# A graph layer over an 8192 x 8192 matrix: TensorE takes mask and product matmuls of two steps at a time, from step 192 on

## The chip, the cores and the metric

The kernel runs on one core of a Trainium2 chip. The metric is the device time of one execution in microseconds (us). The program has one instruction stream for each engine: TensorE (PE, with its weight loads as PEld), VectorE (DVE), ScalarE (ACT), GpSimd (POOL) and SyncE (SP). They run side by side and wait for each other through semaphores.

## The reference

x is 8192 x 64, adj is 8192 x 8192 in fp32, symmetric in its pattern, with few non-zero entries. In short:

```python
Ax = adj @ x
x1 = layernorm(x + 1.0 - 0.1 * x - 0.01 * sum(x * Ax, axis=1))
A  = adj - diag(adj)
plus, minus = (A > 0) @ x1, (A < 0) @ x1              # sums over neighbours
edge = gru(concat(plus, minus), x1)                   # 64-wide gates
att  = softmax(where(A > 0, e_plus, where(A < 0, e_minus, -9e15)), axis=1)
node = gru((att * A) @ (x1 @ W_gat), x1)              # e_plus depends on the row alone
out  = layernorm(x1 + diag(adj) * edge + diag(adj) * node)
```

So each row block of 512 rows needs three large products: adj with x, then A with x1, and the 0/1 mask of A with x1, besides a count of the entries.

## The kernel before

adj does not fit on the chip, so it is streamed. A **unit** is a row block k (512 rows) by a window w (2048 columns): 4 MB, loaded by four DMAs of 1 MB into one of three regions of the tile `ring`. A unit has four **steps** of 512 columns. There are 416 steps in two visits:

- First visit, steps 0 to 255: row block k = 0 to 15, 16 steps each. A step is FIRST (adj with x, and the count of the signs) where x1 of that window isn't known yet, and BOTH (adj with x and x1 at once, mask with x1, count) where it is. Blocks 12 to 15 (steps 192 to 255) have 4 FIRST steps and then 12 BOTH steps each.
- Second visit, steps 256 to 415: the windows that are still missing for x1, as SECOND steps (adj with x1, mask with x1). The blocks come in the order k = 0, 12, 1, 13, 2, 14, 3, 15, 4, 8, 5, 9, 6, 10, 7, 11. I number them i = 0 to 15 in that order.

What each engine does for step n, in order of n:

- VectorE turns the step's four chunks in place (L979), as soon as its unit has landed.
- ScalarE makes the mask, `mask[:, n % 2]` or `signs[n % 2]` (L575, L572), and for BOTH a second pass for the signs (L581). There are two mask buffers, so the mask of step n first waits until TensorE has used that of step n - 2 (`s_masked`).
- TensorE has two routines. `products(step)` multiplies the turned chunks: L782 for BOTH, L789 for FIRST, L793 for SECOND, the latter two as pairs of 64-column matmuls that lie side by side. `masked(step)` multiplies the mask: L810 with x1, and L821 for the count in four 32-column tiles. I write **P(n)** and **M(n)** for them. Every fp32 matmul shows as two passes in the trace, so four products are "x8".

For each block of the second visit a **chain** of small work follows, the two GRU cells and the norm. It is spread over the loop by step number: the chain of block i has a number c (273, 283, 293, ... 423, ten steps apart), and each of its parts stands on its engine behind the work of step c + something. TensorE: logits at c+3 (L866), turn_h at c+4 (L828), spread c+7 (L885), gate_of_h c+8 (L892), gates_r_in c+9 (L901 to L905), gate_z c+10 (L910, L911), turn_back c+15 (L917). ScalarE: lows c+1 (L630, L631), rows_of_h c+2 (L621), exps c+6, keep_turned_h c+7, keep_gate_of_h c+10, reset_gate c+11 (L656), update_gate c+12 (L663), candidate c+13 (L670). VectorE: add_sums c+5 (L1056, L1058), softmax c+7, probability c+9, scale c+11, reset c+14 (L1112, L1116), state_part c+16 (L1122), read_back c+19. GpSimd: add_saved c+5 (L442), and more that matters less. Chains overlap: where chain c is at c+1, the chain before it is at its own +11.

Each engine takes its list in order; nothing is reordered at run time. Two waits in `products` and `turn_h` matter below. The accumulator banks alternate between blocks, so a block's first products wait until the sums of two blocks before have been read by add_sums (`s_sums`). And turn_h writes the bank that the state_part of the chain before it reads (`s_state_part`). For even i up to 12 the first step of block i + 2 is just c + 3 of chain i; for odd i it is c + 5 or c + 9.

The count of the last first-visit block is closed by outer_sums (L851, L854) four steps after the block, and VectorE's norm of the last window waits for it (L1002, L1013 and on).

Of the kernel before, what the change touches and what calls it, by code (L numbers as in the profile page):

```python
# [731 lines left out]
def tensor_program(pe, v):  # L732
    nc, plan, ps = v["nc"], v["plan"], v["ps"]
# [22 lines left out]
    def columns(step, i):  # L756
        return ring[:, step.unit.region, :, Q * (CPS * step.m + i):Q * (CPS * step.m + i + 1)]

    def products(step):

        n, block = step.n, step.block
        bank, other = block.number % 2, 2 + block.number % 2
        pe.wait_ge(v["s_turned"], n + 1)
        if n == 0:
            pe.wait_ge(v["s_weights_kept"], 13)
        if step.opens and block.number >= 2:
            back = block.number - 2
            if back < plan.K:
                pe.wait_ge(v["s_weighed"], 2 * (back + 1))
                if back >= 4:  # L770
                    pe.wait_ge(v["s_partials_saved"], 2 * (back - 3))
            else:
                pe.wait_ge(v["s_sums"], 2 * (back - plan.K + 1))
        if step.m == 0 and step.kind != SECOND:
            pe.wait_ge(v["s_x"][step.w], 16 * G)
        if step.m == 0 and step.kind != FIRST:
            pe.wait_ge(v["s_h_ready"], step.w + 1)
        end = n == block.end
        for i in range(CPS):
            c, rhs = CPW * step.w + CPS * step.m + i, columns(step, i)  # L780
            if step.kind == BOTH and not (step.opens_masked and i == 0):
                last = mm(ps[:, bank, :], both[:, c, :], rhs, start=False, stop=end and i == CPS - 1,  # L782
                          skip_group_check=True)
            elif step.kind == BOTH:
                mm(ps[LO, bank, :], xh[:, c, 0, :], rhs, start=False, stop=False, skip_group_check=True)
                last = mm(ps[HI, bank, :], xh[:, c, 1, :], rhs, start=True, stop=False, skip_group_check=True)
            elif step.kind == FIRST:
                o = ps[LO, bank, :] if i % 2 == 0 else ps[HI, other, :]
                last = mm(o, xh[:, c, 0, :], rhs, start=step.opens and i < 2, stop=end and i >= CPS - 2,  # L789
                          skip_group_check=True)  # L790
            else:
                o = ps[LO, bank, :] if i % 2 == 0 else ps[HI, bank, :]
                last = mm(o, xh[:, c, 1, :], rhs, start=step.opens and i < 2, stop=end and i >= CPS - 2,  # L793
                          skip_group_check=True)
        last.then_inc(v["s_products"], 1)

    def masked(step):

        n, block = step.n, step.block
        end = n == block.end  # L800
        pe.wait_ge(v["s_masks"], n + 1)
        if step.kind != FIRST:
            if step.opens_masked and step.kind == BOTH and block.k >= 5:
                pe.wait_ge(v["s_partials_saved"], 2 * (block.k - 4))
            if step.m == 0:
                pe.wait_ge(v["s_h_low"], step.w + 1)
            bank = MASKED if step.kind == BOTH else 2 + block.number % 2
            for i in range(CPS):
                c = CPW * step.w + CPS * step.m + i
                last = mm(ps[:, bank, :], parts[:, c, :], v["mask"][:, n % 2, i, :],  # L810
                          start=step.opens_masked and i == 0, stop=end and i == CPS - 1, skip_group_check=True)
        if step.kind != SECOND:
            if step.opens and block.k:
                pe.wait_ge(v["s_count_kept"], block.k)
            elif step.opens:
                pe.wait_ge(v["s_ones32_made"], 1)
            for i in range(CPS):
                marks = v["signs"][n % 2][:, i, :]
                if step.kind == BOTH:
                    marks = v["mask"][:, n % 2, i, :].bitcast(BF16)[:, 1::2]  # L820
                last = mm(ps[Q * i:Q * i + Q, COUNTS, :], v["ones32"][:, :], marks, start=step.opens, stop=end,  # L821
                          skip_group_check=True, tile_position=(0, Q * i))
        last.then_inc(v["s_masked"], 1)
# [8 lines left out]
    def turn_x(block):  # L832
        pe.wait_ge(v["s_rows_x_loaded"][block.k % 2], 16 * (block.k // 2 + 1))
        if block.k:
            pe.wait_ge(v["s_x_turned_kept"], block.k)
        turn_rows(v["xn"][:, block.k % 2, :, :], TURN).then_inc(v["s_x_turned"], 1)

    def outer_sums(block):

        k, g = block.k, block.k % 4  # L840
        pe.wait_ge(v["s_count_kept"], k + 1)
        pe.wait_ge(v["s_weighed"], 2 * (k + 1))
        if k:
            pe.wait_ge(v["s_counts_read"], k)
        else:
            pe.wait_ge(v["s_pick_made"], 3 + G)
            pe.wait_ge(v["s_consts"], 1)
        if k >= 4:
            pe.wait_ge(v["s_cfactor"], k // 4)
        for a in range(4):  # L850
            mm(ps[:, SMALL, CPW + a:CPW + a + 1], v["count"][:, P * a:P * a + P], v["pick4"][:, :],  # L851
               start=True, stop=True, skip_group_check=True)
        for c in range(CPW):
            last = mm(ps[Q * g:Q * g + Q, SMALL, c:c + 1], v["weighed"][:, Q * c:Q * c + Q], v["one"][:, :],  # L854
                      start=True, stop=True, skip_group_check=True, tile_position=(0, Q * g))
        last.then_inc(v["s_outer"], 1)

    def logits(block):
        pe.wait_ge(v["s_sums"], 2 * (block.i + 1))
        if block.i:  # L860
            pe.wait_ge(v["s_tanh_z"], block.i)
        else:
            pe.wait_ge(v["s_cfactor"], plan.W)
            pe.wait_ge(v["s_counts_read"], plan.K)
        for a in range(4):
            last = mm(ps[:, GATE_HN, a:a + 1], v["sums"][LO, P * a:P * a + P], v["va"][LO, 0, 0:1],  # L866
                      start=True, stop=True, skip_group_check=True)
        last.then_inc(v["s_logits_out"], 1)

    def turn_h(block):  # L870
        pe.wait_ge(v["s_h_rows"], 4 * (block.i + 1))
        if block.i:
            pe.wait_ge(v["s_state_part"], block.i)
        else:
            pe.wait_ge(v["s_x_turned_kept"], plan.K)
        turn_rows(v["xn"][:, block.i % 2, :, :], STATE).then_inc(v["s_h_turned"], 1)
# [31 lines left out]
    def gate_z(block):  # L908
        pe.wait_ge(v["s_h_part"], block.i + 1)
        mm(ps[LO, GATE_Z, :], v["w_edge"][:, 1, :], v["sums"][:, :], start=True, stop=True, skip_group_check=True)  # L910
        mm(ps[HI, GATE_Z, :], v["w_node"][:, 1, :], v["wsum"], start=True, stop=True,  # L911
           skip_group_check=True).then_inc(v["s_gate_z"], 1)

    def turn_back(block):
        pe.wait_ge(v["s_state"], block.i + 1)
        for a in range(4):
            last = mm(ps[:, BACK, D * a:D * a + D], v["state"][:, P * a:P * a + P], v["two"][:, :],  # L917
                      start=True, stop=True, skip_group_check=True)
        last.then_inc(v["s_turned_back"], 1)

    def missed():
# [2 lines left out]
        mm(ps[0:1, 2, 0:plan.K], v["one"][:, :], v["seen_k"][:, 0, :], start=True, stop=True,  # L924
           skip_group_check=True).then_inc(v["s_missed"], 1)

    for n in range(plan.tail):
        if 1 <= n <= plan.total:
            masked(plan.steps[n - 1])
        if n < plan.total:  # L930
            products(plan.steps[n])
        if block := plan.by_first.get(n - 1):
            turn_x(block)
        if block := plan.by_end.get(n - 4):
            outer_sums(block)
        if block := plan.by_chain.get(n - 15):
            turn_back(block)
        if block := plan.by_chain.get(n - 10):
            gate_z(block)
        if block := plan.by_chain.get(n - 3):  # L940
            logits(block)
        if block := plan.by_chain.get(n - 4):
            turn_h(block)
        if block := plan.by_chain.get(n - 7):
            spread(block)
        if block := plan.by_chain.get(n - 8):
            gate_of_h(block)
        if block := plan.by_chain.get(n - 9):
            gates_r_in(block)
        if n == plan.chains[-1].chain + 11:  # L950
            missed()
# [722 lines left out]
```

## Time and profile before

| | before |
|---|---|
| median of 3 runs | 1634.13 us |
| lowest, highest | 1629.86, 1638.35 us |
| the profiled execution | 1628.44 us, its span 1626.7 us |
| PE, ACT, DVE, POOL busy | 1499.4, 1149.4, 1103.4, 222.1 us |
| step 192 issued, step 256 issued | 695.4, 977.6 us |
| last mask products of step 415 end | 1571.2 us |

The span is from the first to the last instruction. The three runs lie within 8.5 us of each other, and the profiled execution is a little faster than all three. Busy time of PE is that of overlapping, pipelined matmuls; whether PE waits is seen better from the start times of its instructions.

### The profile page before, as it was taken

How to read it: one execution, taken by the hardware profiler on the slowest of the kernel's cores; microseconds unless marked ns; L12 is line 12 of the kernel's file. 1: busy time of each engine (PE TensorE's matmuls, PEld its weight loads, DVE VectorE, ACT ScalarE, POOL GpSimd, SP SyncE). 2: the span in 40 equal slices, each digit the busy share in tenths (PEclk: the TensorE clock that was granted, in tenths of full speed). 3: DMA queues.
4: the chain of work that ended last, by engine and by line, in shares of the span. 5: the costliest groups of instructions: out<-in, count | busy, mean ns of one | idle time of the engine just before them, and what ended most of it. 6: DMA issues, size and time to landing. Idle time of an engine off the chain costs nothing.

```text
span 1626.7 us, 18816 instructions
## 1 busy us (share of the span) xinstructions
PE 1499.4 (92%) x7182; PEld 630.2 (39%) x7182; DVE 1103.4 (68%) x802; ACT 1149.4 (71%) x1307; POOL 222.1 (14%) x301
## 2 busy tenths in 40 slices
PE   0888988999989999999999998999999999999984
PEld 0222222334334444444444443444444444444432
DVE  2487878776785665675645538887777777878742
ACT  0776767787867987878878875776676777666660
POOL 3000000000010000010000000012233242333243
PEclk9999999999999999999999999999999999999995
DMA  9999999999987988967867867988888888998800
GB/s 270 267 367 367 368 363 327 314 331 337 325 285 238 316 274 264 309 230 235 279 228 238 271 207 251 344 292 287 300 292 271 288 297 282 298 301 270 268 20 8
DMA packets 240270, 450.46 MB, mean 277 GB/s; under 512 B 24496, under 2 KB 24512, under 8 KB 240176
## 3 DMA queue, kind: packets, MB, share of 16 engines
q1 hardware_dynamic: 122256, 219.20, 41.8%
q10 hardware_dynamic: 114048, 219.17, 40.2%
q0 software_dynamic: 3872, 10.85, 2.2%
q8 instruction: 58, 0.95, 0.2%
q14 instruction: 36, 0.29, 0.1%
HBM read 443.94 MB, written 5.24 MB: 276 GB/s over the span
## 4 chain that ended last, share of the span: by engine, by line
PE 71%; DMA 13%; DVE 5%; ACTq 3%; issue 3%; POOL 2%; ACT 1%; POOLq 0%; SPq 0%; DVEq 0%
PE ps L782 21%; PE ps L793 16%; PE ps L810 15%; DMA ring<-in_adj 13%; PE ps L789 7%; DVE ring L979 4%; PE ps L821 3%; ACTq L308 2%; PE ps L828 1%; ACTq L299 1%; PE ps L917 1%; PE ps L892 1%; PE ps L866 1%; PE ps L904 1%; PE ps L885 1%
## 5 line engine op out<-in xcount | busy, mean ns | idle before, releaser
L979 DVE STREAM_TRANSPOSE ring<-ring 128x2048 f32<-128x2048 f32 x416 | 934.6, 2285 | 183.7 <-DMA ring<-in_adj 144.4
L575 ACT ACTIVATE mask<-ring 128x2048 fp32r<-128x2048 uint32 x256 | 488.6, 1909 | 238.9 <-PE ps L810 151.1
L572 ACT ACTIVATE signs<-ring 128x2048 bf16<-128x2048 f32 x160 | 305.5, 1910 | 108.4 <-DVE ring L979 79.1
L789 PE MATMUL ps<-ring,xh 128*64 128x512 f32 x1280 | 320.7, 623 | 32.6 <-DVE ring L979 30.1
L782 PE MATMUL ps<-ring,xh 128*128 128x512 f32 x744 | 346.6, 608 | 0.0
L810 PE MATMUL ps<-mask,parts 128*128 128x512 f32 x1024 | 334.1, 448 | 0.4
L793 PE MATMUL ps<-ring,xh 128*64 128x512 f32 x1280 | 311.6, 608 | 6.1 <-DVE ring L979 4.5
L810 PEld LDWEIGHTS ps<-mask,parts 128*128 128x128 f32 x1024 | 180.2, 188 | 158.1 <-issue 105.9
L782 PEld LDWEIGHTS ps<-ring,xh 128*128 128x128 f32 x744 | 134.0, 190 | 162.6 <-issue 161.4
L581 ACT ACTIVATE junk<-ring 128x2048 bf16<-128x2048 f32 x96 | 181.9, 1894 | 0.0
L789 PEld LDWEIGHTS ps<-ring,xh 128*64 128x64 f32 x1280 | 79.3, 139 | 167.3 <-issue 117.3
L793 PEld LDWEIGHTS ps<-ring,xh 128*64 128x64 f32 x1280 | 78.0, 136 | 156.5 <-issue 145.9
L988 DVE TENSOR_TENSOR weighed<-ps,xT 64x512 f32<-64x512 f32 x32 | 21.9, 684 | 138.9 <-PE ps L782 138.4
L383 POOL DMA_DIRECT2D xn<-in_x x16 | 12.3, 774 | 683.9 <-PE ps L828 683.9
L821 PE MATMUL ps<-signs,ones 128*32 128x512 bf16 x640 | 66.2, 395 | 4.8 <-ACT count L597 2.8
L821 PEld LDWEIGHTS ps<-signs,ones 128*32 128x32 bf16 x640 | 17.7, 93 | 119.2 <-ACT signs L572 77.7
L1112 DVE SCALAR_TENSOR_TENSOR xh<-xh 128x512 f32<-128x512 f32 x16 | 15.4, 964 | 62.8 <-ACT xh L656 62.8
L575 ACT ACTIVATION_READ_ACCUMULATOR mask<-ring 128x1 f32 x256 | 47.7, 186 | 0.0
L421 POOL TENSOR_TENSOR ring<-ring,not_ident 128x512 f32<-128x512 f32 x16 | 20.5, 1280 | 177.3 <-DMA ring<-in_adj 177.3
L821 PE MATMUL ps<-mask,ones 128*32 128x512 bf16 x384 | 39.3, 399 | 0.0
L828 PEld LDWEIGHTS ps<-ident,xn 128*64 128x64 f32 x512 | 30.8, 140 | 17.8 <-issue 17.8
L828 PE MATMUL ps<-ident,xn 128*64 128x128 f32 x512 | 34.4, 278 | 0.0
(160 smaller groups left out, 912.5 us busy)
## 6 DMA issues: line engine op xcount, KB each, us to landing
ring<-in_adj SPq DMA_DIRECT2D x208, 1024.0 KB, 13.0
ring<-in_adj ACTq DMA_DIRECT2D x208, 1024.0 KB, 13.7
partial_sums<-sav POOLq DMA_DIRECT2D x12, 256.0 KB, 7.1
sav<-partial_sums POOLq DMA_DIRECT2D x12, 256.0 KB, 4.6
xn<-in_x POOLq DMA_DIRECT2D x16, 128.0 KB, 6.5
out<-yo POOLq DMA_DIRECT2D x16, 128.0 KB, 5.9
xh<-in_x SPq DMA_DIRECT2D x8, 128.0 KB, 19.1
xh<-in_x ACTq DMA_DIRECT2D x8, 128.0 KB, 19.9
```

The costliest lines, as they stand in the source:

```text
L308: eng.dma_start(v["xh"][Q * g:Q * g + Q, CPW * w:CPW * w + CPW, 0, :], v["x"][WIN * w + BANK * g:WIN * w + BANK * g + BANK, :].rearrange(" ...
L572: sc.activation(v["signs"][n % 2][:, :, :].rearrange(chunked, i=Q), at, ACT.Sign, accum_out=v["sign_sum"][:, column:column + 1]).then_inc( ...
L575: sc.activation(v["mask"][:, n % 2, :, :].rearrange(chunked, i=Q), at.bitcast(U32), ACT.Sign, accum_out=v["seen"][:, column:column + 1]).t ...
L581: sc.activation(v["junk"][:, :].rearrange("p (f c i) -> p f c i", f=RB, i=Q), at, ACT.Sign, accum_out=v["sign_sum"][:, column:column + 1]) ...
L782: last = mm(ps[:, bank, :], both[:, c, :], rhs, start=False, stop=end and i == CPS - 1, skip_group_check=True)
L789: last = mm(o, xh[:, c, 0, :], rhs, start=step.opens and i < 2, stop=end and i >= CPS - 2, skip_group_check=True)
L793: last = mm(o, xh[:, c, 1, :], rhs, start=step.opens and i < 2, stop=end and i >= CPS - 2, skip_group_check=True)
L810: last = mm(ps[:, bank, :], parts[:, c, :], v["mask"][:, n % 2, i, :], start=step.opens_masked and i == 0, stop=end and i == CPS - 1, skip ...
L821: last = mm(ps[Q * i:Q * i + Q, COUNTS, :], v["ones32"][:, :], marks, start=step.opens, stop=end, skip_group_check=True, tile_position=(0, ...
L828: last = mm(ps[half, bank, P * a:P * a + P], rows[:, a, :], ident[:], start=True, stop=True, skip_group_check=True)
L979: ve.transpose(square, square).then_inc(v["s_turned"], 1)
L988: ve.tensor_tensor(out=v["weighed"][half, :], in0=ps[half, o, :], in1=v["xT"][half, k % 2, :], op=ALU.mult).then_inc(v["s_weighed"], 1)
```

## The change

The loop of TensorE's program is written differently from step `in_pairs` = 192 on. No instruction is added or removed, on any engine, and no other engine's program is touched. Up to step 192 TensorE goes M(n-1), P(n), as before. From there on it goes, for every even n, M(n-2), M(n-1), P(n), P(n+1); for odd n it takes only the small parts (chains, turn_x, outer_sums) that stand at n.

```diff
+    in_pairs = plan.visit[3 * plan.K // 4].first
     for n in range(plan.tail):
-        if 1 <= n <= plan.total:
+        if n <= in_pairs:
+            if n:
+                masked(plan.steps[n - 1])
+            if n < in_pairs:
+                products(plan.steps[n])
+        if in_pairs < n <= plan.total and n % 2 == 0:
+            masked(plan.steps[n - 2])
             masked(plan.steps[n - 1])
-        if n < plan.total:
+        if in_pairs <= n < plan.total and n % 2 == 0:
             products(plan.steps[n])
+            products(plan.steps[n + 1])
         if block := plan.by_first.get(n - 1):
             turn_x(block)
```

TensorE's list in the second visit, around the number c of a chain (an odd step number): before, from the products of step c to those of step c+4.

```order
L793 MATMUL ps<-ring,xh 64x512 x4
L910 MATMUL ps<-sums,w_edge 64x512
L911 MATMUL ps<-xh,w_node 64x512
L810 MATMUL ps<-mask,parts 128x512 x4
L793 MATMUL ps<-ring,xh 64x512 x4
L810 MATMUL ps<-mask,parts 128x512 x4
L793 MATMUL ps<-ring,xh 64x512 x4
L810 MATMUL ps<-mask,parts 128x512 x4
L793 MATMUL ps<-ring,xh 64x512 x4
L866 MATMUL ps<-va,sums 128x1 x4
L810 MATMUL ps<-mask,parts 128x512 x4
L793 MATMUL ps<-ring,xh 64x512 x4
```

After the change, the same place, from gate_z to turn_h:

```order
L910 MATMUL ps<-sums,w_edge 64x512
L911 MATMUL ps<-xh,w_node 64x512
L810 MATMUL ps<-mask,parts 128x512 x8
L793 MATMUL ps<-ring,xh 64x512 x8
L810 MATMUL ps<-mask,parts 128x512 x8
L793 MATMUL ps<-ring,xh 64x512 x8
L866 MATMUL ps<-va,sums 128x1 x4
L828 MATMUL ps<-ident,xn 64x128 x8
L810 MATMUL ps<-mask,parts 128x512 x8
```

M(c-1) stood ahead of P(c) and gate_z (L910) and stands behind both now; between M(c-1) and P(c+3) there are two pairs of products and masks now (M(c-1), M(c), P(c+1), P(c+2), M(c+1), M(c+2)), where before there were also P(c) and gate_z. turn_h (L828) follows logits (L866) at once.

The same list at the start of row block 13 in the first visit, from the end of block 12 to the first BOTH step: before,

```order
L821 MATMUL ps<-mask,ones_64 32x512 x4
L789 MATMUL ps<-ring,xh 64x512 x4
L821 MATMUL ps<-signs_61,ones_64 32x512 x4
L789 MATMUL ps<-ring,xh 64x512 x4
L828 MATMUL ps<-ident,xn 64x128 x8
L821 MATMUL ps<-signs_62,ones_64 32x512 x4
L789 MATMUL ps<-ring,xh 64x512 x4
L821 MATMUL ps<-signs_61,ones_64 32x512 x4
L789 MATMUL ps<-ring,xh 64x512 x4
L851 MATMUL ps<-pick_67,count 128x1 x4
L854 MATMUL ps<-one,weighed 32x1 x16
L821 MATMUL ps<-signs_62,ones_64 32x512 x4
```

and after the change:

```order
L821 MATMUL ps<-mask,ones_64 32x512 x4
L789 MATMUL ps<-ring,xh 64x512 x8
L828 MATMUL ps<-ident,xn 64x128 x8
L821 MATMUL ps<-signs_61,ones_64 32x512 x4
L821 MATMUL ps<-signs_62,ones_64 32x512 x4
L789 MATMUL ps<-ring,xh 64x512 x8
L851 MATMUL ps<-pick_67,count 128x1 x4
L854 MATMUL ps<-one,weighed 32x1 x16
L821 MATMUL ps<-signs_61,ones_64 32x512 x4
L821 MATMUL ps<-signs_62,ones_64 32x512 x4
```

Counts and products of FIRST steps alternate in twos now, and outer_sums (L851, L854) stands one count earlier.

## Rows read from the trace of the kernel before

**Rows 1.** The page: busy time by engine, and the chain that ended last
```profile
PE 1499.4 (92%) x7182; PEld 630.2 (39%) x7182; DVE 1103.4 (68%) x802; ACT 1149.4 (71%) x1307; POOL 222.1 (14%) x301
...
PE 71%; DMA 13%; DVE 5%; ACTq 3%; issue 3%; POOL 2%; ACT 1%; POOLq 0%; SPq 0%; DVEq 0%
```

**Rows 2.** Busy time by stretch: PE, PEld, DVE, ACT, POOL, PE clock, DMA share, GB/s
```profile
985.00:1022.00 37.00, 32.11 (x160) 13.49 (x158) 30.64 (x25) 19.96 (x21) 2.92 (x1) 1.00 0.81 277
1073.40:1561.50 488.10, 487.09 (x2264) 213.28 (x2262) 372.47 (x350) 342.08 (x430) 146.45 (x189) 1.00 0.84 277
1561.50:1626.70 65.20, 34.99 (x158) 18.02 (x154) 20.53 (x48) 19.50 (x33) 28.88 (x38) 0.70 0.04 11
```

**Rows 3.** Timeline of PE, second visit, P(319) to spread: start, us, engine, line, operation
```profile
1206.72 1.94 PE L793 MATMUL ps<-ring,xh 128*64 128x512 f32 x8
1208.59 1.20 PE L810 MATMUL ps<-mask,parts 128*128 128x512 f32 x4
1209.72 1.94 PE L793 MATMUL ps<-ring,xh 128*64 128x512 f32 x8
1211.49 1.04 PE L885 MATMUL ps<-ident,prob 128*64 128x128 f32 x8
```

**Rows 4.** Timeline of PE in two cuts inside M(319): its second and third matmul
```profile
1208.93 0.40 PE L810 MATMUL ps<-mask,parts 128*128 128x512 f32 x1
...
1209.16 0.39 PE L810 MATMUL ps<-mask,parts 128*128 128x512 f32 x1
```

**Rows 5.** Timeline of all engines, chain i = 4, c = 313: M(312) to P(316)
```profile
1184.04 1.19 PE L810 MATMUL ps<-mask,parts 128*128 128x512 f32 x4
...
1185.33 1.91 ACT L575 ACTIVATE mask<-ring 128x2048 fp32r<-128x2048 uint32 x1 [2.13 <-PE ps L810]
...
1188.57 0.69 ACT L656 ACTIVATE xh<-ps,brz 128x512 f32<-128x512 f32 x1
...
1193.68 0.68 DVE L1058 TENSOR_TENSOR sums<-ps,lows 64x512 f32<-64x512 f32 x1
...
1195.00 1.94 PE L793 MATMUL ps<-ring,xh 128*64 128x512 f32 x8
```

**Rows 6.** Timeline of all engines, chain i = 5, c = 323: mask(324) to turn_h
```profile
1222.65 1.91 ACT L575 ACTIVATE mask<-ring 128x2048 fp32r<-128x2048 uint32 x1 [2.14 <-PE ps L810]
...
1226.02 1.27 POOL L442 TENSOR_TENSOR lows<-lows,sav 128x512 f32<-128x512 f32 x1 [3.52 <-ACT lows L631]
...
1226.60 1.23 DVE L1112 SCALAR_TENSOR_TENSOR xh<-xh 128x512 f32<-128x512 f32 x1 [5.39 <-ACT xh L656]
...
1231.54 0.68 DVE L1058 TENSOR_TENSOR sums<-ps,lows 64x512 f32<-64x512 f32 x1
...
1234.18 1.05 PE L866 MATMUL ps<-va,sums 64*128 64x1 f32 x8
1234.37 0.65 DVE L1122 TENSOR_TENSOR xh<-ps,xh 128x512 f32<-128x512 f32 x1
...
1238.06 1.04 PE L828 MATMUL ps<-ident,xn 128*64 128x128 f32 x16
```

**Rows 7.** Timeline of all engines, chain i = 10, c = 373: add_sums and P(376)
```profile
1418.60 0.68 DVE L1058 TENSOR_TENSOR sums<-ps,lows 64x512 f32<-64x512 f32 x1
...
1419.38 1.08 PE L793 MATMUL ps<-ring,xh 128*64 128x512 f32 x4
```

**Rows 8.** Timeline of all engines: VectorE behind outer_sums, and P(276)
```profile
990.65 0.16 DVE L1002 TENSOR_TENSOR cz<-ps,dsign 128x4 f32<-128x4 f32 x1 [4.41 <-PE ps L854]
...
1046.61 1.08 PE L793 MATMUL ps<-ring,xh 128*64 128x512 f32 x4 [1.46 <-issue]
```

**Rows 9.** Timeline of PE: FIRST step 208
```profile
765.93 1.94 PE L789 MATMUL ps<-ring,xh 128*64 128x512 f32 x8
767.79 0.40 PE L821 MATMUL ps<-signs,ones 128*32 128x512 bf16 x4
```

**Rows 10.** Timeline of PE: mask and count of BOTH step 230
```profile
861.22 1.50 PE L810 MATMUL ps<-mask,parts 128*128 128x512 f32 x4
862.65 0.41 PE L821 MATMUL ps<-mask,ones 128*32 128x512 bf16 x4
```

## The prediction

> **What bounds the kernel now.** I read the page first: TensorE is busy for 92% of the span and the chain that ended last runs through it for 71% [rows 1]. The table by stretch then says where. From 1073.4 to 1561.5 us, which is the second visit from its second chain to its last, TensorE is busy 487.1 of 488.1 us, with VectorE and ScalarE at some 75% [rows 2]. From 985 to 1022 us it is not (32.1 of 37 us): there VectorE is the limit, because the norm of the last window stands between its turns. The last 65.2 us are the latency of the last two chains. In the row blocks 12 to 15 of the first visit TensorE goes through its list without a gap again, with the exception of some waits at the head of a block.
>
> "Busy" hides what matters here, so I looked at start times. In the second visit P(319) starts at 1206.72, its mask work at 1208.59, and P(320) at 1209.72 [rows 3]. A step is 1.87 us of products and 1.13 us of mask work, 3.00 in all. Ten steps with the parts of a chain take 1222.65 - 1185.33 = 37.32 us, by the masks of steps 314 and 324 [rows 5, 6].
>
> The last view is the timeline of all engines around a chain. It shows a dependency loop that fits into this order with nearly nothing to spare. M(c-1) starts at 1184.04; the mask of c+1 needs the buffer that it frees and starts at 1185.33; behind that mask ScalarE takes lows and reset_gate, the latter at 1188.57. Then come VectorE's reset, a turn, and add_sums, whose last part is done at 1193.68 + 0.68 = 1194.36. P(316), step c+3, needs it, and starts at 1195.00 [rows 5]. So the data is there 10.32 us after M(c-1) started, and TensorE comes by after 10.96. In chain 373 it is already late: add_sums ends at 1419.28 and P(376) starts at 1419.38, about 0.1 us behind its data [rows 7].
>
> **What the change adds and removes: the switches.** No instruction comes or goes, so the gain can only be the seams between kinds of matmul. Inside M(319) the second matmul starts at 1208.93 and the third at 1209.16: 0.23 us each [rows 4]. Four of them would be 0.92; the block takes 1.13, so 0.21 is lost at its two ends (0.34 for the first matmul, 1208.59 to 1208.93, and the rest at the end). Products lead to spread, which is 64 columns wide like themselves, in 1211.49 - 1209.72 = 1.77 us, and to the mask work, 128 wide, in 1.87: another 0.10 [rows 3]. The first product of a block shows about 0.05 more than the others, my estimate as half of that 0.10. One full set of seams is then 0.21 + 0.10 + 0.05 = 0.36 us, and a pair of SECOND steps has one set instead of two. It makes no difference whether a small part stands between products and masks, since the seam moves with it.
>
> This agrees with a rule of the Trainium skill: "TensorEngine Tiling (Array Packing)", section Key Properties, says that changing the tiling mode drains TensorE, while moving between tiles of one mode does not. The trace shows that drain as these 0.1 us each. Taken alone, the rule says that the change makes the kernel faster; that is the first rival below.
>
> Per ten steps of the second visit: 5 x 0.36 = 1.8 us less, so 37.32 becomes 35.5 if nothing waits.
>
> BOTH steps gain nothing. A pair M, M, P, P drops one seam from the 32-column counts to the 128-column products and gets one from the counts to the 128-column mask work; the masks take 1.43 us to the counts (861.22 to 862.65), about 0.5 over four times 0.23, in either order [rows 10]. I take 0 for the 24 pairs. Bounds: 24 x 0.36 = 8.6 us gained, if the new seam is free, and as much lost if it is dearer by a set.
>
> FIRST steps have two pairs in each of the four blocks. A product block there is 767.79 - 765.93 = 1.86 us, as in the second visit [rows 9]. Between 0 and 2 x 0.36 a block; I take 0.5, since one kind of seam stays: **-2.0 us** for four blocks. VectorE's norm of window 3 waits 4.41 us for outer_sums of block 15 [rows 8], and in the new order outer_sums stands ahead of M(258) and behind two pairs: 1.13 + 2 x 0.36 = **-1.85 us**. From there VectorE sets the pace up to P(276), which waits for its data anyway (1.46 us idle before it [rows 8]), so the shorter PE work between is worth nothing.
>
> **What it adds: a wait on the loop.** Now M(c-1) stands behind P(c) and gate_z, and only M(c-1), M(c), P(c+1), P(c+2), M(c+1), M(c+2) lie between its start and P(c+3). That is two pairs less their seams: a pair 2 x 3.00 - 0.36 = 5.64, and M, M with 2 x 1.13 - 0.21 = 2.05, so 7.69 us in place of 10.96. The loop's path is ScalarE and VectorE work that doesn't get shorter, since ScalarE was idle 2.13 us ahead of that mask and VectorE waited for reset_gate. With 0.06 us for the semaphore the data is there after 1194.42 - 1184.04 = 10.38 [rows 5].
>
> - Even i with k below 4 (c = 293, 313, 333): P(c+3) waits 10.38 - 7.69 = 2.69 us. Period 35.5 + 2.69 = 38.19 against 37.32: +0.87 each, **+2.6** for three.
> - Even i with k from 4 on (c = 353, 373, 393): GpSimd's add_saved runs beside VectorE's reset, whose first half then takes 1.23 us [rows 6]. add_sums ends 1232.22 - 1222.65 = 9.57 us after the mask's start and not 9.03. The wait is 3.23, the period 38.73: +1.41 each, +4.2, less 0.1 that chain 373 waits today: **+4.1**.
> - Odd i (c = 283, 303, ... 403; seven, all with add_saved): P(c+3) isn't the head of a block and doesn't wait, but turn_h does. It overwrites what state_part reads, and state_part ends at 1234.37 + 0.65 = 1235.02, 12.37 us after the mask's start or 13.66 after M(c-1)'s (1.29 between them [rows 5]). Today turn_h comes at 1238.06, with 3 us to spare [rows 6]. In the new order it is reached after 7.69 + (2 x 1.87 - 0.15) + 1.0 for logits (1.05 us busy) = 12.28. Wait 1.44 with the semaphore, period 36.94: -0.38 each, **-2.7** for seven.
>
> What is queued behind these waits on TensorE is the rest of the period, so all of it moves. Masks of the next steps are made on time then; the one of step c+2 would be 0.6 us late, inside the same wait.
>
> Entry: P(276) is tied to VectorE, and M(282), from which the next loop starts, now has P(283) and gate_z ahead of it, 1.87 + 0.9 (estimated: gate_z is two passes of the four that make 1.87), less four pairs' seams of 0.36: **+1.3**. Exit: behind M(412) the last chains are bound by latency and not by TensorE, and no step's products wait there: 0.
>
> **Sum:** -2.0 - 1.85 + 2.6 + 4.1 - 2.7 + 1.3 = **+1.5 us**. The profiled execution takes 1628.44 us (span 1626.7 and 1.7 around it) and would take 1630. It lies 5.7 us below the median of the three runs, 1634.13; by that median the forecast is 1635.6, and I say 1636.
>
> **Rivals.**
> - *The seams are saved and nothing waits: faster.* Some 72 SECOND pairs at 0.36 are 26 us, and with the 2 us of FIRST 28: 1606 us. For it: TensorE is busy nearly throughout [rows 2]. It needs VectorE to reach add_sums 2.7 us sooner after M(c-1); against it stands that VectorE was idle for 5.39 us before reset, waiting for ScalarE's reset_gate [rows 6], and that P(376) waits for add_sums already [rows 7]. Chance 0.10. This is where the rule of "TensorEngine Tiling (Array Packing)" in the Trainium skill, taken alone, would lead.
> - *The seams aren't saved: slower.* The 0.36 is put together from small differences. A wait swallows whatever lies between M(c-1) and the wait, so only the three later pairs of a period count: 39 pairs, 14 us, with FIRST and the entry 17: 1636 + 17 = 1653. It decides (over 0.5%) once more than half of a seam set stays, about 0.2 us a pair. Chance 0.20.
> - *The clock.* Six waits of about 3 us are new. If the granted clock fell behind each from 2.4 to 1.2 GHz for as long as 3 us of work, each would cost some 1.5 us more: +9, 1645 us. Against it: from 985 to 1022 us TensorE was idle for 4.9 us in several pieces and the granted clock stayed 1.00 [rows 2]. Chance 0.08.
> - *The new seam of BOTH is free:* -8.6, 1627 us. Chance 0.06.
>
> **How the numbers follow.** The forecast has 0.56. The time is that of it, 1636. The range reaches to 1627 for a free seam in BOTH, and up to 1652 for seams that mostly stay; outside are the first rival and the tail of the second: **1626 to 1652**. A difference under 0.5%, 8 us, can't be told from none, as the runs of before lie 8.5 us apart. Faster 0.14 (first rival, part of BOTH), slower 0.28 (seams, clock, and a tail of the forecast), same 0.58.
>
> **What the profile after would show.** Two P of 1.8 us and two M of 1.0 us behind each other; VectorE's add_sums ending 0.1 us ahead of P(c+3) in every even chain, with PE idle 2.7 to 3.2 us before it; turn_h some 1.4 us late in odd ones; periods that alternate, 38.2 to 38.7 and 36.9 us. I'm wrong if the periods are all 35.5, or if PE waits at another place, such as turns that wait for a load.

## The result: 1% slower, where the forecast was no difference

| | before | after |
|---|---|---|
| median us (4 runs each) | 1631.99 | 1649.15 |
| lowest, highest | 1625.77, 1638.35 | 1645.64, 1652.20 |
| profiled execution, its span | 1628.44, 1626.7 | 1647.49, 1645.8 |
| mean granted clock of TensorE | 0.980 | 0.965 |

The ratio is 1.0104, with a 95% interval from 1.0079 to 1.0129. The forecast was 1636 us, no difference that can be told, within 1626 to 1652.

The profile after. Page, the busy times and the chain that ended last, against [rows 1]:

```profile
PE 1498.9 (91%) x7182; PEld 647.8 (39%) x7182; DVE 1104.5 (67%) x802; ACT 1143.2 (69%) x1307; POOL 220.8 (13%) x301
...
PE 63%; DMA 16%; DVE 10%; issue 5%; POOL 3%; ACTq 2%; ACT 1%; POOLq 0%; DVEq 0%; SPq 0%
```

Busy time is the same, but VectorE's share of the chain has doubled from 5% to 10%. That fits TensorE waiting for it; the timelines below show where. Busy time by stretch, with the granted clock third from the end; the first answers to the second of [rows 2], steps 284 to 414 of the second visit ("the stage" from here on: from the start of mask 284 to that of mask 414):

```profile
1070.50:1579.35 508.85, 484.32 (x2264) 227.06 (x2263) 371.55 (x349) 338.65 (x429) 145.35 (x189) 0.97 0.80 265
1196.90:1200.30 3.40, 3.40 (x10) 1.20 (x8) 3.40 (x3) 2.74 (x5) 1.30 (x2) 0.50 0.99 319
1579.35:1645.80 66.45, 36.93 (x146) 18.83 (x144) 22.80 (x48) 19.38 (x33) 28.71 (x38) 0.63 0.04 11
```

The stage takes 508.85 us in place of 488.10, and the granted clock in it is 0.97 and not 1.00. The second row is one of its dips: 3.4 us at 0.50, that is at 1.2 GHz in place of 2.4. There are nine such stretches of 3.4 us in the stage after (two of them adjacent), and one before. Part by part, by start times in the two profiled executions:

| part | forecast | measured |
|---|---|---|
| steps 0 to 191, untouched | 0 | -2.2 |
| P(192) to P(256) | -2.0 | -1.2 |
| P(256) to P(276) | -1.85 | -1.3 |
| P(276) to mask 284 | +1.3 | +1.8 |
| the stage | +4.0 | +20.75 |
| mask 414 to the end | 0 | +1.2 |

Two of the small rows hold in every trace on record. P(192) to P(256) takes 281.04 to 281.06 us in all six runs with pairs there and 282.25 to 282.36 in the others without a dip in it. P(276) to mask 284 takes 26.8 us in the runs that go step by step there, where no dip falls into it, and 28.4 or more in those with pairs. The -1.3 us of P(256) to P(276) doesn't hold: that part took 69.0 us in the profiled execution of before and 67.5 in that of another kernel with the same order there (`before_moves`, below). How early step 192 is reached differs most: from 693.2 us (after) to 705.7, though no kernel changes anything ahead of it.

So the question is the stage. The timeline of all engines after, chain i = 4 (c = 313), answers to [rows 5]:

```profile
1185.72 2.12 PE L810 MATMUL ps<-mask,parts 128*128 128x512 f32 x8
1187.01 1.91 ACT L575 ACTIVATE mask<-ring 128x2048 fp32r<-128x2048 uint32 x1 [3.88 <-PE ps L810]
...
1190.25 0.69 ACT L656 ACTIVATE xh<-ps,brz 128x512 f32<-128x512 f32 x1
...
1192.88 1.20 PE L810 MATMUL ps<-mask,parts 128*128 128x512 f32 x4 [0.33 <-ACT mask L575]
...
1195.36 0.68 DVE L1066 TENSOR_TENSOR sums<-ps,lows 64x512 f32<-64x512 f32 x1
...
1196.14 5.35 PE L793 MATMUL ps<-ring,xh 128*64 128x512 f32 x16 [2.07 <-issue]
```

The loop is as forecast: add_sums (now L1064, L1066) ends at 1196.04 and P(316) starts at 1196.14, 10.42 us after M(312); the forecast was 10.38. TensorE's idle time in it is 2.07 us ahead of P(316) and 0.33 for the mask of c+2 (M(315)), 2.4 in all where 2.69 was forecast. But its 16 matmuls then take 5.35 us, where undisturbed ones take 3.65. The same view for chain i = 5 (c = 323), against [rows 6]:

```profile
1225.99 0.50 PE L810 MATMUL ps<-mask,parts 128*128 128x512 f32 x1
...
1238.99 0.65 DVE L1130 TENSOR_TENSOR xh<-ps,xh 128x512 f32<-128x512 f32 x1
...
1239.78 1.09 PE L828 MATMUL ps<-ident,xn 128*64 128x128 f32 x16 [0.88 <-DVE xh L1130]
1240.81 3.40 PE L810 MATMUL ps<-mask,parts 128*128 128x512 f32 x8
```

turn_h comes 13.79 us after M(322) (forecast 13.72) and waits 0.88 us for state_part. The eight mask matmuls behind it take 3.40 us in place of some 2.1: a dip from 1241.3 to 1244.7 us.

### The profile page after: what moved, and what is told of

It is laid out like the page before. It is cut to its first block, busy times and chain, and to the rows that moved or that the text cites. A ratio compares the mean times of both kernels' runs of the same rounds, so it can differ in the third digit from the quotient of the medians.

```text
span 1645.8 us, 18816 instructions
## 1 busy us (share of the span) xinstructions
PE 1498.9 (91%) x7182; PEld 647.8 (39%) x7182; DVE 1104.5 (67%) x802; ACT 1143.2 (69%) x1307; POOL 220.8 (13%) x301
## 4 chain that ended last, share of the span: by engine, by line
PE 63%; DMA 16%; DVE 10%; issue 5%; POOL 3%; ACTq 2%; ACT 1%; POOLq 0%; DVEq 0%; SPq 0%
PE ps L782 20%; DMA ring<-in_adj 16%; PE ps L810 12%; PE ps L793 10%; PE ps L789 8%; DVE ring L987 7%; PE ps L821 3%; PE ps L828 2%; ACTq L299 1%; PE ps L917 1%; PE ps L854 1%; PE ps L851 1%; PE ps L885 1%; PE ps L892 1%; PE ps L785 1%
## 5 line engine op out<-in xcount | busy, mean ns | idle before, releaser
L782 PE MATMUL ps<-ring,xh 128*128 128x512 f32 x744 | 338.5, 602 | 0.0
L810 PE MATMUL ps<-mask,parts 128*128 128x512 f32 x1024 | 312.8, 438 | 4.7 <-ACT mask L575 4.7
L810 PEld LDWEIGHTS ps<-mask,parts 128*128 128x128 f32 x1024 | 185.9, 191 | 124.7 <-issue 81.5
L793 PEld LDWEIGHTS ps<-ring,xh 128*64 128x64 f32 x1280 | 88.8, 141 | 195.0 <-issue 181.8
L789 PEld LDWEIGHTS ps<-ring,xh 128*64 128x64 f32 x1280 | 80.5, 140 | 176.8 <-issue 121.9
L828 PE MATMUL ps<-ident,xn 128*64 128x128 f32 x512 | 35.9, 284 | 8.0 <-DVE xh L1130 8.0
L421 POOL TENSOR_TENSOR ring<-ring,not_ident 128x512 f32<-128x512 f32 x16 | 20.5, 1279 | 168.8 <-DMA ring<-in_adj 168.8
L828 PEld LDWEIGHTS ps<-ident,xn 128*64 128x64 f32 x512 | 30.2, 141 | 17.8 <-issue 17.7
```

The lines of the kernel that those rows point to most:

```text
L421: gp.tensor_tensor(out=diag, in0=diag, in1=v["not_ident"][:, unit.k % 4, :].unsqueeze(1).to_broadcast([P, RB, Q]), op=ALU.mult).then_inc(v ...
L828: last = mm(ps[half, bank, P * a:P * a + P], rows[:, a, :], ident[:], start=True, stop=True, skip_group_check=True)
```

## The experiments

Three theories. **Loop:** the new waits ahead of P(c+3) and turn_h. **Clock:** waits bring dips of the granted clock, and these cost more than forecast. **Seams:** pairs save less than 0.36 us each. Below, the stage is measured alike in each run; it holds the chains and leaves out the first visit and the tail, whose dips differ from run to run.

**Which visit.** Pairs only in steps 192 to 255, and pairs only from step 256 on (`in_pairs = plan.first_steps`). The edit of the first, against the changed kernel; `...` marks a cut here and in the diffs below:

```diff
+    in_pairs, singly = plan.visit[3 * plan.K // 4].first, plan.first_steps
...
+        if 0 < n <= in_pairs or singly < n <= plan.total:
+            masked(plan.steps[n - 1])
-        if in_pairs < n <= plan.total and n % 2 == 0:
+        if in_pairs < n <= singly and n % 2 == 0:
...
+        if n < in_pairs or singly <= n < plan.total:
+            products(plan.steps[n])
-        if in_pairs <= n < plan.total and n % 2 == 0:
+        if in_pairs <= n < singly and n % 2 == 0:
```

> Pairs only in the first visit (steps 192 to 255), the second visit step by step as before. Loop theory (the loss is in the second visit: waits on the loop through ScalarE and VectorE, and what the clock does behind them): the 256 to 415 part takes what it took before, the first visit's blocks 12 to 15 gain the 1.2 us that the trace after shows, and outer_sums comes no earlier than before by more than that: 1630 to 1632 us against 1632, no difference that can be measured, ten-step periods of 37.3 us. Rival, that the pairs as such are dear (BOTH pairs, or a later mask): slower by some 5 us or more.

> Pairs only in the second visit, from step 256 on. Loop theory: the whole loss is here, so 1648 to 1652 us, ratio to before about 1.011, with PE idle 2.1 us ahead of P(c+3) in even chains and some 1 us ahead of turn_h in odd ones. Rival: near 1632, if the loss came in with the first visit's pairs.

first_only: 1631.15 us, ratio 0.9994 [0.9978, 1.0011]. second_only: 1652.69 us, 1.0136 [1.0111, 1.0161]. The stage of the first, and of the second:

```profile
1076.80:1562.53 485.73, 485.26 (x2264) 212.87 (x2264) 373.76 (x350) 342.10 (x430) 146.53 (x189) 1.00 0.84 279
```

```profile
1080.29:1584.21 503.92, 480.01 (x2264) 225.71 (x2263) 371.36 (x349) 338.67 (x429) 145.07 (x189) 0.98 0.82 267
```

The whole loss is in the second visit. This stage has no dip, so 485.7 us is what it takes step by step at full clock; the 488.1 of before hold one dip. second_only runs the same order there as the changed kernel and happened to have six dips and not nine: it is 4.9 us shorter, 1.6 us for each dip fewer.

**The clock.** The changed kernel, with matmuls that nobody reads put into the waits; they add work and leave the output as it is:

```diff
+    def keep_busy(count):
+        for _ in range(count):
+            mm(ps[:, SMALL, 128:512], parts[:, 0, :], parts[:, 0:3, :], start=True, stop=True, skip_group_check=True)
...
+                if back > plan.K and back % 2 == 0:
+                    pe.wait_ge(v["s_tanh_z"], back - plan.K)
+                    keep_busy(12)
                 pe.wait_ge(v["s_sums"], 2 * (back - plan.K + 1))
...
             pe.wait_ge(v["s_tanh_z"], block.i)
+            if block.i % 2:
+                keep_busy(5)
```

> The changed kernel with useless matmuls in the waits: 12 of 128 x 384 ahead of the wait for add_sums in the chains with even i from 2 on, 5 ahead of logits in those with odd i, into a part of a bank that nothing reads. The output is the same. They take about 0.18 us each, 2.1 and 0.9 us, which is at most the wait itself. Clock theory (nine stretches of 3.4 us at half the granted clock cost about 11 of the 21 us that the second visit lost, and they come because TensorE idles): most of these stretches go, granted clock 1.00 from 1073 to 1580 us, and the time falls by 8 to 13 us to 1636 to 1641, although work was added. Rival (the waits alone make the loss, the clock has its dips by chance): as many dips as after, and 1649 or some us more.

Its stage, and its timeline of PE around the P(c+3) of chain i = 4 (L761 the useless matmuls, L817 masks, L800 products):

```profile
1078.96:1575.30 496.34, 489.84 (x2371) 239.10 (x2370) 371.70 (x349) 338.70 (x430) 145.46 (x189) 1.00 0.83 272
```

```profile
1198.41 1.20 PE L817 MATMUL ps<-mask,parts 128*128 128x512 f32 x4 [0.35 <-ACT mask L575]
1199.45 2.25 PE L761 MATMUL ps<-parts 128*128 128x384 f32 x12
1201.63 3.65 PE L800 MATMUL ps<-ring,xh 128*64 128x512 f32 x16
```

1642.90 us, ratio 1.0065 [1.0043, 1.0087]: faster than the changed kernel with more work in it (its four runs, 1640.72 to 1644.66 us, all lie below the 1645.64 to 1652.20 of the changed kernel). The wait is filled, P(c+3) runs in 3.65 us, no dip is left in the stage, and it takes 12.5 us less, 1.4 us for each of nine dips. The median fell by 6 us only and so missed the 1636 to 1641 that I expected; the profiled execution reached step 192 at 701.9 us in place of 693.2, so it lost 8.8 us ahead of everything that any of these edits touches. The clock theory holds. The 496.3 - 485.7 = 10.6 us that stay are waits and seams, with some that the fill itself adds where it is longer than the wait (chain 323 takes 37.51 us here, chain 303 of the changed kernel without a dip 37.39).

**The waits, one at a time.** Turn_h one step later (`n - 5`), and add_sums one turn earlier (`n - 4`), each in the changed kernel:

```diff
-        if block := plan.by_chain.get(n - 5):
+        if block := plan.by_chain.get(n - 4):
             add_sums(block)
```

> The changed kernel with turn_h one step later alone (c+5). Loop theory: the wait ahead of turn_h goes, that ahead of P(c+3) in even chains stays (2.1 and 2.7 us). Odd periods about 36.5 us, even ones 38.6 and 39.1 without a dip. Clock theory: dips of 3.4 us only behind the six waits that are left, some 1.6 us each: 498 us for the stage in place of 508.9, the kernel 1638 us. Rival (dips come by chance or from odd chains too): dips in odd chains stay.

> The changed kernel with VectorE's add_sums one turn earlier (behind step c+4 in place of c+5). Loop theory: its path to P(c+3) gets one turn of 2.3 us shorter, so the wait ahead of P(c+3) goes from 2.1 or 2.7 us to 0 to 0.5; turn_h then waits in every chain, as its data come no sooner (about 1.0 us, 0.5 more for the mask of c+2). Periods near 37.4 us in all 13 and fewer dips of the clock: 508.9 us from mask 284 to mask 414 becomes 486 to 495, the kernel 1626 to 1635 us. Rival (the seams between kinds of matmul, or ScalarE, set the period): no change, 1649.

turn_later: 1643.84 us, 1.0085 [1.0054, 1.0116]. sums_early: 1642.40 us, 1.0071 [1.0050, 1.0091]. Their stages, and the place where the second waits:

```profile
1076.42:1572.82 496.40, 477.58 (x2264) 223.49 (x2263) 375.89 (x349) 338.71 (x429) 145.16 (x189) 0.99 0.81 272
```

```profile
1072.90:1571.26 498.36, 476.77 (x2264) 226.31 (x2263) 371.71 (x349) 338.69 (x430) 144.99 (x189) 0.99 0.83 271
```

```profile
1302.67 0.69 DVE L1064 TENSOR_TENSOR xh<-ps,lows 64x512 f32<-64x512 f32 x1 [1.79 <-POOL lows L442]
...
1308.42 0.64 DVE L1130 TENSOR_TENSOR xh<-ps,xh 128x512 f32<-128x512 f32 x1
...
1309.21 1.93 PE L828 MATMUL ps<-ident,xn 128*64 128x128 f32 x16 [2.08 <-DVE xh L1130]
```

turn_later's stage was expected at 498 us and takes 496.4. It has three dips, all behind the wait ahead of P(c+3), and three other even chains whose wait is as long (2.1 to 2.7 us) have none. So a wait makes a dip possible, not sure. sums_early did what I expected up to chain 333, with periods of 37.4 and 36.8 us and no dip. In the odd chains from 343 on it didn't: add_sums comes so early there that it waits 1.79 us for GpSimd's add_saved, state_part is late by as much, and turn_h waits 2.08 us in chain 343, 2.8 to 3.3 in the later ones, and gets a dip each time; these periods are 40.2 to 41.4 us. I had left GpSimd out of that expectation.

**Both at once, and the control.**

> The changed kernel with add_sums one turn earlier and TensorE's turn_h one step later (c+5), so that both waits go. sums_early showed PE idle 2.1 us ahead of turn_h in four chains, with a dip of the clock behind each. Loop theory: no wait left but 0.5 us for the mask of step c+2; periods of 36.4 us in all chains, 474 us in place of 508.9, no dip of the clock in the second visit, the kernel 1610 to 1620 us, faster than before by about 1%. Rival (pairs save nothing that lasts): 1632 or more.

> A control: the kernel before, without pairs, with the two moves alone (add_sums one turn earlier, turn_h one step later). In sums_early_turn_later both stand with the pairs, at a ratio of 0.994. If the pairs make that gain, this one is level with before: periods of 37.3 us, 488 us for the stage, 1632 us, ratio 0.998 to 1.003. Rival (the moves make it, pairs nothing): ratio near 0.994.

```profile
1074.94:1553.86 478.92, 473.36 (x2264) 221.15 (x2263) 372.78 (x349) 339.05 (x430) 145.55 (x189) 1.00 0.86 282
1565.00:1590.00 25.00, 16.81 (x87) 12.66 (x87) 10.94 (x29) 8.29 (x16) 12.47 (x17) 0.66 0.06 17
```

```profile
1079.50:1569.12 489.62, 489.04 (x2264) 212.56 (x2264) 371.94 (x350) 342.16 (x429) 145.64 (x189) 1.00 0.83 277
```

Pairs with both moves: 1623.67 us, ratio 0.9942 [0.9921, 0.9962], faster than both kernels. Clock 1.00 in the stage and 479 us, 30 less than the changed kernel. It isn't the 1610 to 1620 that I expected: periods are 36.8 and not 36.4 us, and its profiled tail shows 17 us at half clock between 1565 and 1590. The moves without pairs: 1635.47 us, 1.0023 [1.0005, 1.0042], periods of 37.6 us. So the gain is the pairs', 0.8 us for ten steps. That is less than half of the 1.8 that the prediction put down for seams; a wait of 0.33 us for the mask of c+2 is in it.

**Waits without pairs.** In the kernel before, add_sums one turn later (`n - 6`):

> The kernel before, no pairs, with VectorE's add_sums one turn later (behind step c+6, and so behind state_part). This lengthens the loop by 2.3 + 0.65 us and makes the waits without any pair. Loop theory alone: PE waits 2.4 us (k < 4) or 2.9 us (k from 4 on) ahead of P(c+3) in even chains and about 1.0 us ahead of logits in odd ones; 488 us from mask 284 to mask 414 become 511, the kernel 1655. Clock theory: the granted clock now falls behind these waits here too, where it stayed at 1.00 in all but one place before: four or more dips of 3.4 us in this stage and 5 to 12 us on top, 1660 to 1667. Rival (the dips belong to pairs of equal matmuls, not to waits): at most two dips and 1655. Rival (add_sums isn't on the path at all): 1632.

```profile
1080.85:1627.50 546.65, 517.46 (x2264) 224.52 (x2264) 369.54 (x349) 342.06 (x429) 146.99 (x189) 0.93 0.75 247
1212.70:1222.90 10.20, 9.21 (x26) 4.36 (x28) 6.47 (x9) 2.25 (x3) 2.08 (x2) 0.50 1.06 372
```

```profile
1209.19 1.20 PE L810 MATMUL ps<-mask,parts 128*128 128x512 f32 x4
1213.69 3.68 PE L793 MATMUL ps<-ring,xh 128*64 128x512 f32 x8 [3.30 <-issue]
1217.30 1.86 PE L866 MATMUL ps<-va,sums 64*128 64x1 f32 x8
```

1703.34 us, ratio 1.0453 [1.0409, 1.0497]. Dips come without any pair, so they belong to waits. The size I missed by far: 1660 to 1667 was expected. Waits are 3.3 us ahead of P(c+3) in even chains and some 1.4 ahead of logits in odd ones, and from the end of the former the clock stays low for 10.2 us at a stretch, in five of six chains, and the stage is 58 us longer. Two chains have no dip, 283 with a period of 38.65 us and 293 with 40.70. Thirteen such periods (seven odd, six even) would be 514.8 us, close to the 511 forecast for waits alone; the other 31.9 us come with 71.7 us at half clock, which is 1.5 us for every 3.4. So what I missed is how long the clock stays low and how often, not what it costs while it does.

**Another phase.** Pairs from step 257 on, alone and with add_sums early (`odd_second`, `odd_sums_early`), shown against the changed kernel:

```diff
-    in_pairs = plan.visit[3 * plan.K // 4].first
+    in_pairs = plan.first_steps + 1
...
-        if in_pairs <= n < plan.total and n % 2 == 0:
+        if in_pairs <= n < plan.total and (n - in_pairs) % 2 == 0:
```

> Pairs in the second visit only, and begun one step later, at step 257, so that P(c), P(c+1) and M(c), M(c+1) go together; nothing else is changed. The same number of seams is saved less one. Between the start of M(c-1) and P(c+3) there are now M, P, P, gate_z, M, M, P: about 9.3 us in place of 7.7, and turn_h comes some 4 us later. Loop theory: PE waits 1.1 us (k < 4) or 1.6 us (k from 4 on) ahead of P(c+3), and nowhere in odd chains; periods 37.0, 37.5 and 36.0, 476 us for the stage, the kernel 1618 to 1626 us, faster than before. Rival (pairs as such delay the masks and cost): 1640 or more, as in the changed kernel.

> Pairs in the second visit from step 257 on, and add_sums one turn earlier. Loop theory: no wait left ahead of P(c+3), periods of 36.0 us throughout, 468 us, no dip of the clock, 1608 to 1616 us. Rival (something else, such as loads or ScalarE, bounds a period near 37): no better than pairs from step 257 alone.

1682.19 us, 1.0314 [1.0268, 1.0361], and 1655.59 us, 1.0147 [1.0097, 1.0198]. Both expectations failed. The timeline of ScalarE in odd_second, c = 323, shows why for the first:

```profile
1243.95 1.91 ACT L575 ACTIVATE mask<-ring 128x2048 fp32r<-128x2048 uint32 x1 [4.82 <-PE ps L810]
1245.98 0.69 ACT L649 ACTIVATE xh<-ps,bhn 128x512 f32<-128x512 f32 x1
1246.56 1.90 ACT L575 ACTIVATE mask<-ring 128x2048 fp32r<-128x2048 uint32 x1
```

The mask of step c+1, where the loop starts, stands behind the mask of c and keep_gate_of_h. In the step-by-step order these were done long before; in this phase M(c-2) and M(c-1) come together, so both masks are released together and the loop starts some 1.5 us late. PE then waits about 2.6 us ahead of P(c+3) in even chains (3.6 in chain 373), and 1.3 to 4.5 us ahead of logits in odd ones. I had counted TensorE's list and not ScalarE's.

odd_sums_early goes in periods of 36.2 to 37.3 us up to chain 333. Its long periods (41.5 to 42.5 us) are the odd chains from 343 on, as in sums_early, and GpSimd is what they wait for. The timeline of all engines in chain 343:

```profile
1310.08 1.30 POOL L421 TENSOR_TENSOR ring<-ring,not_ident 128x512 f32<-128x512 f32 x1 [7.19 <-DMA ring<-in_adj]
...
1315.66 1.28 POOL L442 TENSOR_TENSOR lows<-lows,sav 128x512 f32<-128x512 f32 x1
...
1317.02 0.69 DVE L1068 TENSOR_TENSOR xh<-ps,lows 64x512 f32<-64x512 f32 x1 [4.37 <-POOL lows L442]
...
1318.49 0.27 PE L866 MATMUL ps<-va,sums 64*128 64x1 f32 x1 [3.52 <-DVE sums L1070]
```

GpSimd waits 7.19 us for a load ahead of L421 and then takes its list in order, so add_saved (L442) starts at 1315.66 only; add_sums waits 4.37 us for it, and logits 3.52 us for add_sums. In the other three long periods add_sums waits 4.0 to 5.9 us for add_saved.

## Why the prediction missed its point

- *TensorE bounds the second visit, and a loop just fits into its order:* right. first_only and second_only put the whole loss behind step 256.
- *Two pairs lie between M(c-1) and P(c+3), and P(c+3) waits:* right. The loop is right to 0.1 us: 10.42 us from M(c-1) against 10.38, and 13.79 against 13.72 for turn_h. TensorE idles a little less in it than forecast (2.4 against 2.69 us).
- *First visit -2.0:* some 60% of it came, -1.2 to -1.3 in every trace. *Earlier outer_sums -1.85:* not shown; the -1.3 measured is within the spread of that part between kernels with the same order. *Entry +1.3:* +1.8.
- *The seam moves with a small part:* wrong, and the term of 1.8 us per ten steps is mis-sized by it. Where two small parts stand together there is a seam between them that I counted as nothing. The timeline of PE after, from gates_r_in to gate_z:

```profile
1223.98 0.64 PE L904 MATMUL ps<-sums,wie 64*64 64x512 f32 x1
...
1224.46 0.59 PE L904 MATMUL ps<-sums,wie 64*64 64x512 f32 x1
...
1224.98 0.64 PE L910 MATMUL ps<-sums,w_edge 128*64 128x512 f32 x1
...
1225.46 0.59 PE L910 MATMUL ps<-sums,w_edge 128*64 128x512 f32 x1
```

0.52 us from L904 to L910, 0.48 from one L910 to the next, against 0.42 between equal matmuls in the middle of a block: 0.15 us for this seam. The new order has two more such places in a period, spread ahead of gate_of_h and logits ahead of turn_h, at some 0.1 us each: 0.20 us from the last L885 to L892 and 0.18 from the last L866 to L828, where two of the same line start 0.11 apart. Periods without a dip take 36.93 to 37.39 us in odd chains (303, 343, 383, 403) and 39.10 in chain 393, where 36.94 and 38.73 were forecast: 0 to 0.45 us more. Over the 13 chains that is some 4 us, an estimate from these periods; the rest of what waits and seams cost beyond the forecast stays open.
- *The clock, a rival at 0.08 and +9 us:* this is the step that failed. The 1.5 us for a dip was right (1.4 to 1.6 measured). What was wrong is that waits were taken to leave the clock alone, and that only the six waits ahead of P(c+3) were counted: three of the nine dips stand behind waits ahead of turn_h, of 0.88 to 1.75 us. I argued from the 37 us around 1000 us in which TensorE was idle in pieces and kept its clock. The runs show that such a stretch proves little: the same part has a dip in the trace after (999.0 to 1002.4 us) and in most of the other runs. The trace of before had a dip in the stage too, which the average of 1.00 over 488 us in [rows 2] hides:

```profile
1459.34 1.05 PE L866 MATMUL ps<-va,sums 64*128 64x1 f32 x8 [0.68 <-DVE sums L1058]
```

```profile
1461.50:1465.00 3.50, 3.50 (x11) 1.07 (x12) 3.43 (x7) 2.00 (x2) 2.55 (x2) 0.51 0.86 307
```

The only wait above 0.3 us in that stage, 0.68 us ahead of logits in chain 383, is followed by its only dip. Nine dips in the stage after cost 12.5 us by `filled`. The page "TensorE: Matmul & The Clock Gate" of the Trainium skill, section "Why this matters for your kernels", warns that TensorE falls back to half its clock in idle gaps between bursts of matmuls. These runs agree in kind: there is no dip in the stage where the waits are filled, and stretches of 10.2 us come only at waits of 3.2 us or more. The gaps that the page means are longer than most of these waits; dips came here at waits of 0.9 to 2.6 us too, and for such waits the measurement decides.
- *Seams are saved at all:* right, by the control: 478.9 us against 489.6.
- *The range:* the 1649.15 us lie within 1626 to 1652, but by luck. The upper end was drawn for seams that stay; what filled the room were dips of the clock.

Stage in sum: 485.7 without dips, + 4.0 forecast, + 6.5 for seams (some 4 of it) and what is left open, + 12.5 for dips, is 508.7.

## What to carry to other kernels

Ahead of a reorder of a busy engine, look for what another engine makes from its results and hands back, and compare the time of that loop with the work that the new order leaves between its two ends; a loop that just fits turns a saving into a wait. Price a wait of TensorE by the clock too: here the dips cost as much again as the waits and seams together. Then shorten the loop's path, or move its consumer, and the same reorder pays (0.994 in place of 1.010).

## What the runs showed of the hardware

- The granted clock fell to 0.50 in pieces of 3.4 us, or of 6.8 and 10.2 us. In the stages of all twelve profiled executions, each dip begins inside a wait of TensorE of 0.68 us or more, or at most 2.2 us behind its end. The four that have no dip there (first_only, filled, before_moves, sums_early_turn_later) have no wait above 0.71 us.
- Waits of the same length don't always bring one: of the six waits of 2.1 to 2.6 us in turn_later three did.
- Matmuls of no use in the wait keep the clock at 1.00: nine dips before, none after, and 12.5 us less.
- A dip of 3.4 us costs 1.4 to 1.6 us, by three comparisons: filled, second_only, and the 31.9 us of before_sums_late.
- The low time grows faster than the waits. The waits ahead of P(c+3) and turn_h in the stage after, 0.4 to 2.6 us long, brought 31 us at half clock; those of before_sums_late, 1.3 to 3.3 us long, brought 72.
